# Embedding, attention and FFN tower: quarter loads of wk and wq, Gram-matrix variance, reciprocals on VectorE, new engine orders

**Trace summary.** How to read it: one execution, slowest core, us unless ns; L and a number is a source line. 1 busy time by engine, 2 the same in 40 slices (tenths; PEclk the granted TensorE clock), 3 DMA queues, 4 the chain that set the end, 5 groups by cost and what they waited for, 6 DMA issues and landing times.

```text
span 130.1 us, 2070 instructions; the slowest of 8 cores (128.1 to 130.1 us)
## 1 busy us (share of the span) xinstructions
PE 109.0 (84%) x641; PEld 68.6 (53%) x641; DVE 75.3 (58%) x167; ACT 72.5 (56%) x217; POOL 82.8 (64%) x88
## 2 busy tenths in 40 slices
...
GB/s 25 84 134 131 226 272 331 341 295 320 280 302 307 292 328 317 320 315 292 248 307 353 203 27 158 131 200 0 161 0 26 215 5 0 0 0 3 81 0 81
DMA packets 14486, 23.13 MB, mean 178 GB/s; under 512 B 1440, under 2 KB 6560, under 8 KB 14476
## 3 DMA queue, kind: packets, MB, share of 16 engines
...
q10 hardware_dynamic: 768, 0.03, 0.3%
...
...
## 4 chain that ended last, share of the span: by engine, by line
PE 64%; DVE 12%; POOL 7%; ACT 6%; issue 4%; DMA 4%; SPq 1%; ACTq 0%; DVEq 0%; POOLq 0%
PE scores L701 8%; PE bank L741 6%; PE bank L677 5%; ACT probs L404 5%; PE scores L757 4%; PE scores L758 4%; DMA emb_w<-tok_b 4%; PE bank L773 4%; PE bank L774 4%; PE bank L758 3%; PE bank L757 3%; PE scores L657 3%; POOL w_lo L337 3%; PE bank L709 3%; PE scores L677 3%
## 5 line engine op out<-in xcount | busy, mean ns | idle before, releaser
L404 ACT ACTIVATE probs<-scores,neg_max 128x256 f32<-128x256 f32 x64 | 29.5, 481 | 8.7 <-DVE neg_max L512 7.7
L337 POOL TENSOR_TENSOR w_lo<-w,w_hi 128x512 fp32r<-128x512 f32 (+1 forms) x24 | 28.3, 1200 | 0.0
L512 DVE TENSOR_REDUCE neg_max<-scores 128x4 f32<-128x1024 f32 x16 | 19.3, 1219 | 7.7 <-PE scores L701 7.7
L701 PE MATMUL scores<-k_split,q_all 64*128 64x512 f32 x64 | 19.1, 677 | 4.9 <-ACT probs L404 4.6
L523 DVE SCALAR_TENSOR_TENSOR probs<-probs,ratio 128x256 f32<-128x256 f32 x32 | 19.0, 634 | 0.4
L331 POOL TENSOR_TENSOR ratio<-sums,minus_one 128x2 f32<-128x2 f32 x16 | 12.2, 762 | 9.6 <-ACT probs L404 9.4
L404 ACT ACTIVATION_READ_ACCUMULATOR probs<-scores,neg_max 128x1 f32 x64 | 13.7, 214 | 0.0
L409 ACT ACTIVATE d_t<-bank 128x512 f32<-128x512 f32 x16 | 9.6, 602 | 4.7 <-PE bank L709 4.7
L709 PEld LDWEIGHTS bank<-ident,probs 128*128 128x128 f32 x64 | 8.0, 156 | 8.1 <-issue 4.5
L709 PE MATMUL bank<-ident,probs 128*128 128x128 f32 x64 | 11.5, 302 | 0.9 <-ACT d_t L409 0.7
L757 PE MATMUL scores<-w_lo,q_t 128*128 128x512 f32 (+1 forms) x28 | 11.1, 398 | 0.0
...
## 6 DMA issues: line engine op xcount, KB each, us to landing
...
```

The lines of the kernel that those rows point to most:

```text
L337: pool.tensor_tensor(low, raw, high.bitcast(F32), ALU.subtract).then_inc(lo_ok, 1)
L404: activation(probs[:, n % SLOTS, a, :], b[0][:, a * T:(a + 1) * T], ACT.Exp, bias=neg_max[:, n, a:a + 1], accum_out=sums[:, n, a:a + 1]).t ...
L512: vec.tensor_reduce(neg_max[:, 2 * n:2 * n + 2, :].rearrange("p u a -> p (u a)"), scores[n % 2][:, :].rearrange("p (a t) -> p a t", a=4), ...
L701: last = matmul(b[s][:, :], q_all[rows, c, y, i * P:(i + 1) * P], k_split[rows, c, :, :].rearrange("p a t -> p (a t)"), start=True, stop=True)
```

**Old kernel.**

- time, median of 3 runs: 132.45 us (132.33 to 133.17)
- span of the profiled execution, slowest core: 130.1 us (cores: 128.1 to 130.1)
- PE (TensorE) busy: 109.0 us, 84%
- POOL (GpSimd) busy: 82.8 us, 64%
- DVE (VectorE) busy: 75.3 us, 58%
- ACT (ScalarE) busy: 72.5 us, 56%
- bytes moved by DMA: 23.13 MB, mean 178 GB/s
- chain that ended last: PE 64%, DVE 12%, POOL 7%, ACT 6%, issue 4%, DMA 4%

**Reference program.**

```python
def tower(x, emb, W, b, Wq, Wk, Wv, Wo, lq1, lk1, lq2, lk2, subln, w13, w2, norm_w):
    h = (emb[x] @ W + b) * sqrt(512)                 # x: (8, 256), emb: 12500 x 75
    n = layernorm(h)                                 # (h - mean) / sqrt(var + 1e-5)
    q, k = ((n @ w.T).reshape(B, T, 16, 2, 16) for w in (Wq, Wk))
    v = (n @ Wv.T).reshape(B, T, 16, 32)
    p1 = softmax(q[..., 0, :] @ k[..., 0, :] * 0.25) # for each of 16 heads
    p2 = softmax(q[..., 1, :] @ k[..., 1, :] * 0.25)
    lam = exp(sum(lq1 * lk1)) - exp(sum(lq2 * lk2)) + LAMBDA_INIT
    a = p1 @ v - lam * (p2 @ v)
    a = a * rsqrt(mean(a * a) + 1e-5) * subln * (1 - LAMBDA_INIT)   # per head
    h = h + a.reshape(B, T, 512) @ Wo.T
    xq = quant(layernorm(h))                         # s = 127 / max|x|; clip(round(x * s)) / s
    x1, x3 = split(xq @ w13.T)                       # 2 x 1408
    gated = relu(x1) ** 2 * x3
    inner = gated * rsqrt(mean(gated ** 2) + 1e-5) * norm_w
    return h + quant(inner) @ w2
```

**Change tried.**

- wq and wk are loaded and multiplied in column pieces of 128, 128 and 256 in place of two halves of 256. The first piece of each is loaded ahead of the wait for the gather. Before, this was the first half of wq.
- The variance of the first layernorm comes from the Gram matrix of the centred embedding weights (GR, YV: 76 x 76) and no longer from the 512-wide embedded tokens. The embedded tokens (EM) are computed near the end of attention. 1/std is spread by a matmul (RV) and multiplied into the turned rows; before, the rows were scaled and turned afterwards.
- The reciprocals of the softmax sums move from GpSimd to a VectorE reciprocal. All of k's splitting by masks is on VectorE; before, GpSimd did half of it.
- All six multiplications by norm_w are on GpSimd (two were on VectorE). Two of the 16 evictions DT, the centring and scaling of the second half and one of the six scalings ahead of the second rounding move to VectorE.
- The converting loads HI no longer wait for wv. The first two are issued ahead of the first layernorm's power, the third waits for 4 mixes and the sixth for 18.
- 34 warm-ups stand first on TensorE; before, 20 stood behind the turning of the embedding weights. The list of fillers is empty (it had 19 matmuls). Banks and all four orders are new.

```diff
--- before.py
+++ after.py
-WARM_UPS = 20
-HALF = D // 2
...
+WARM_UPS = 34
+COLS = [(0, P), (P, P), (2 * P, 2 * P)]
+COLS_OF = [COLS, COLS, [(0, D // 2), (D // 2, D // 2)]]
+PIECE_OF_CHUNK = [0, 1, 2, 2]
...
-AV_BANKS = [5, 6, 5, 6, 5]
-DVE_RESTS = ()
-DVE_NORM_W = ((1, 1), (1, 2))
+AV_BANKS = [7, 6, 5, 3, 7]
+DVE_CENTRES = (1,)
+DVE_SCALES = ((1, 0),)
+BY_ACT = [(i, part) for i in range(TT) for part in range(len(PARTS)) if (i, part) not in DVE_SCALES]
 W2_PIECES = [(0, 3), (3, 6), (6, 8), (8, KF)]
...
-PE_ORDER = [('ET', 0), ('WU', 0), ('VT', 0), ('GW', (0, 0, 0)), ('EM', 0), ('GW', (0, 0, 1)), ('EM', 1), ('GW', (1, 0, 0)), ('GW', (1, 0, 1)), ('GW', (0, 1, 0)), ('VS', 0), ('GW', (0, 1, 1)), ('QK', 0), ('QK', 1), ('S', 0), ('S', 1), ('GW', (1, 1, 0)), ('GW', (1, 1, 1)),
...
-POOL_ORDER = [('LN', 0), ('LN', 1), ('HI', 0), ('RS', 0), ('HI', 1), ('HI', 2), ('RS', 1), ('HI', 3), ('HI', 4), ('HI', 5), ('RS', 2), ('QE', 2), ('QE', 3), ('RS', 3), ('LO', (0, 0)), ('LO', (0, 1)), ('LO', (0, 2)), ('RS', 4), ('RS', 5), ('LO', (0, 3)), ('LO', (1, 0)), ('LO', (1, 1)), ('RS', 6), ('LO', (1, 2)), ('RS', 7), ('MS', 0), ('LO', (1, 3)), ('RS', 8), ('RS', 9), ('LO', (2, 0)), ('LO', (2, 1)), ('LO', (2, 2)), ('RS', 10), ('LO', (2, 3)), ('LO', (3, 0)), ('LO', (3, 1)), ('RS', 11), ('RS', 12), ('MS', 1), ('LO', (3, 2)), ('RS', 13), ('LO', (3, 3)), ('LO', (4, 0)), ('RS', 14), ('HI2', 0), ('RS', 15), ('LO', (4, 1)), ('MS', 2), ('HI2', 1), ('L1', 0), ('LO', (4, 2)), ('LO2', 0), ('MS', 3), ('LO2', 1), ('MS', 4), ('HI2', 2), ('LO2', 2), ('LO', (4, 3)), ('LO', (5, 0)), ('LO', (5, 1)), ('LO', (5, 2)), ('L1', 1), ('LO', (5, 3)), ('LO2', 3), ('HI2', 3), ('G3', (0, 0)), ('LO2', 4), ('LO2', 5), ('G3', (0, 1)), ('LO2', 6), ('LO2', 7), ('G3', (0, 2)), ('G3', (1, 0)), ('I1', 0), ('LO2', 8), ('LO2', 9), ('I1', 1), ('LO2', 10)]
-FILL = {('AV', 0): 2, ('DT', 2): 2, ('SQ', 1): 1, ('U3', (1, 2, 0)): 1, ('DT', 3): 1, ('S', 9): 1, ('U3', (0, 0, 0)): 1, ('SQ', 3): 4, ('S', 11): 1, ('AV', 4): 2, ('DT', 4): 1, ('SQ', 0): 1, ('S', 10): 1}
...
+PE_ORDER = [('WU', 0), ('ET', 0), ('VT', 0), ('GR', 0), ('GW', (1, 0)), ('YV', 0), ('GW', (0, 0)), ('RV', 0), ('GW', (1, 1)), ('QK', 0), ('GW', (0, 1)), ('S', 0), ('QK', 1), ('S', 1), ('GW', (1, 2)), ('S', 2), ('GW', (0, 2)), ('S', 3),
...
+POOL_ORDER = [('HI', 0), ('HI', 1), ('LN', 0), ('GO', 4), ('HI', 2), ('LO', (0, 0)), ('HI', 3), ('LO', (0, 1)), ('LO', (0, 2)), ('LO', (0, 3)), ('LO', (1, 0)), ('LO', (1, 1)), ('MS', 0), ('LO', (1, 2)), ('HI', 4), ('LO', (1, 3)), ('GO', 18), ('HI', 5), ('LO', (2, 0)), ('LO', (2, 1)), ('MS', 1), ('LO', (2, 2)), ('LO', (2, 3)), ('LO', (3, 0)), ('HI2', 0), ('LO', (3, 1)), ('LO', (3, 2)), ('HI2', 1), ('LO', (3, 3)), ('LO', (4, 0)), ('MS', 2), ('LO', (4, 1)), ('L1', 0), ('MS', 3), ('LO', (4, 2)), ('LO', (4, 3)), ('MS', 4), ('LO', (5, 0)), ('LO2', 0), ('LO2', 1), ('LO2', 2), ('HI2', 2), ('LO', (5, 1)), ('HI2', 3), ('L1', 1), ('LO2', 3), ('LO', (5, 2)), ('G3', (0, 0)), ('LO', (5, 3)), ('LO2', 4), ('LO2', 5), ('G3', (0, 1)), ('G3', (0, 2)), ('I1', 0), ('LO2', 6), ('LO2', 7), ('G3', (1, 0)), ('LO2', 8), ('G3', (1, 1)), ('LO2', 9), ('G3', (1, 2)), ('I1', 1), ('LO2', 10)]
+G_ORDER = [n for kind, n in PE_ORDER if kind == "GW"]
+BY_DVE = set(DVE_ORDER)
+
+
+def by_dve(jobs):
+
+    return sum(1 for job in jobs if job in BY_DVE)
+FILL = {}
 
...
-            def load_half(m, src, half):
-                cols = slice(half * HALF, (half + 1) * HALF)
-                sp.dma_start(wqkv[:, m, :, cols], src.rearrange("(k p) e -> p k e", p=P)[:, :, cols]).then_inc(w_in[m][half], 16)
-
-            load_half(0, wq_t, 0)
+            def load_piece(m, src, piece):
+                c0, w = COLS_OF[m][piece]
+                sp.dma_start(wqkv[:, m, :, c0:c0 + w], src.rearrange("(k p) e -> p k e", p=P)[:, :, c0:c0 + w]).then_inc(w_in[m][piece], 16)
+
+            load_piece(1, wk_t, 0)
+            load_piece(0, wq_t, 0)
             for i in range(TT):
                 sp.wait_ge(gathered[i], 16)
-            load_half(1, wk_t, 0)
-            load_half(0, wq_t, 1)
-            load_half(1, wk_t, 1)
-            for half in range(2):
-                load_half(2, wv_t, half)
+            for piece in (1, 2):
+                load_piece(1, wk_t, piece)
+                load_piece(0, wq_t, piece)
+            for piece in range(2):
+                load_piece(2, wv_t, piece)
...
-                    rsqrt(rstd[:, n:n + 1], var_eps[:, n:n + 1], 1, var_ok, n + 1, rstd_ok)
+                    rsqrt(rstd[:, :], var_eps[:, :], TT, var_ok, 1, rstd_ok)
+                elif kind == "GO":
+                    pool.wait_ge(mixed_ok, n)
                 elif kind == "MS":
                     i, c0, chunks = NORMS[n]
                     heads = slice(c0 * HC, (c0 + chunks) * HC)
                     rsqrt(rms[:, i, heads], ms[:, i, heads], chunks * HC, ms_ok, n + 1, rms_ok)
-                elif kind == "QE" and n >= 2:
-                    pool.wait_ge(masks_ok, 3)
-                    pool.wait_ge(k_all_ok, n - 1)
-                    for a in range(2):
-                        pool.tensor_scalar(k_split[:, n, a, :], k_all[:, :], half_mask[:, a:a + 1], None, ALU.mult).then_inc(k_split_ok, 1)
-                elif kind == "RS":
-                    pool.wait_ge(exp_ok, 4 * (n + 1))
-                    us = slice(2 * n, 2 * n + 2)
-                    pool.tensor_tensor(ratio[:, us], sums[:, us, 1], minus_one[:, :], ALU.pow).then_inc(rs_ok, 1)
...
                 elif kind == "HI":
-                    pool.wait_ge(w_in[2][1], 16)
                     pool.dma_start(w13_piece(w13_hi, n), w13_piece(w13_t.rearrange("(k p) f -> p k f", p=P), n)).then_inc(hi_in[n], 16)
...
-                elif kind == "VS":
-                    act.wait_ge(vs_turned, 1)
-                    activation(vs_t[:, :, :], b[0][0:E1, 0:T].rearrange("p (i t) -> p i t", i=TT), ACT.Copy).then_inc(vs_t_ok, 1)
+                elif kind == "GR":
+                    act.wait_ge(gram_done, 1)
+                    activation(gram[:, :], b[0][0:E1, 0:E1], ACT.Copy).then_inc(gram_ok, 1)
                 elif kind == "HE":
-                    act.wait_ge(var_ok, n + 1)
+                    act.wait_ge(emb_done, n + 1)
                     activation(h[:, n, :], b[0][:, :], ACT.Copy, scale=ROOT_D).then_inc(h_ok, 1)
...
                 elif kind == "LN":
-                    dve.wait_ge(emb_done, n + 1)
-                    step(vec.bn_stats(stats[:, n, :], bank[FIXED_BANKS["EM", n]][:, :]))
-                    step(vec.bn_aggr(mv[:, n, :], stats[:, n, :]))
-                    vec.tensor_scalar(var_eps[:, n:n + 1], mv[:, n, 1:2], float(D), EPS, ALU.mult, ALU.add).then_inc(var_ok, 1)
+                    dve.wait_ge(quad_done, 1)
+                    dve.wait_ge(floor_ok, 1)
+                    step(vec.tensor_tensor(squares[:, :, 0:E1], b[0][:, 0:TT * E1].rearrange("p (i e) -> p i e", i=TT), vecs[:, :, :], ALU.mult))
+                    vec.tensor_reduce(var_eps[:, :], squares[:, :, :], AX.X, ALU.add).then_inc(var_ok, 1)
                 elif kind == "VS":
-                    for i in range(TT):
-                        dve.wait_ge(rstd_ok, i + 1)
-                        vec.tensor_scalar(vs[:, i, :], vecs[:, i, :], rstd[:, i:i + 1], None, ALU.mult).then_inc(vs_ok, 1)
+                    dve.wait_ge(rstd_spread, 1)
+                    vec.tensor_tensor(vs_t[:, :, :].rearrange("p i t -> p (i t)"), b[0][0:E1, 0:T], vec_t[:, :, :].rearrange("p i t -> p (i t)"),
+                                      ALU.mult).then_inc(vs_t_ok, 1)
                 elif kind == "VE":
                     dve.wait_ge(v_done, n + 1)
                     vec.tensor_copy(v[:, n, :], b[0][:, :]).then_inc(v_ok, 1)
                 elif kind == "QE":
...
                 elif kind == "QE":
                     dve.wait_ge(masks_ok, 3)
                     dve.wait_ge(k_done, n + 1)
-                    if n < 2:
-                        for a in range(2):
-                            vec.tensor_scalar(k_split[:, n, a, :], b[1][:, 0:T], half_mask[:, a:a + 1], None, ALU.mult).then_inc(k_split_ok, 1)
-                    else:
-                        need(dve, k_split_ok, 2 * n if n > 2 else 0)
-                        vec.tensor_copy(k_all[:, :], b[1][:, 0:T]).then_inc(k_all_ok, 1)
+                    for a in range(2):
+                        vec.tensor_scalar(k_split[:, n, a, :], b[1][:, 0:T], half_mask[:, a:a + 1], None, ALU.mult).then_inc(k_split_ok, 1)
                 elif kind == "LM" and n == 0:
...
                 elif kind == "RT":
-                    dve.wait_ge(rs_ok, n + 1)
+                    dve.wait_ge(exp_ok, 4 * (n + 1))
                     us = slice(2 * n, 2 * n + 2)
+                    step(vec.reciprocal(ratio[:, us], sums[:, us, 1]))
                     vec.scalar_tensor_tensor(out=ratio[:, us], in0=sums[:, us, 0], scalar=neg_lam[:, 0:1], in1=ratio[:, us],
                                              op0=ALU.mult, op1=ALU.mult).then_inc(rt_ok, 1)
...
```

(113 more changed lines are left out.)

80 lines of the change are left out of this document (39 added, 41 removed), and 12 rows, old and new, of tables (FIXED_BANKS, mixed).

**Effect.** Slower: a run takes 4.6% more time than it did.

The changed kernel takes 139.0 us (median of 4 runs, 138.09 to 141.78) against 132.46 us: the ratio is 1.046, with a 95% interval of 1.043 to 1.050. It is slower by 6.5 us in these medians. The profiled execution has a span of 137.4 us on its slowest core.

The account below looks back on a forecast made before the run. TensorE was taken as the limit before the first scores, partly by its order, and in the FFN. The terms gave 132.45 - 6 - 2.5 - 1 + 0.5 = 123.45 us; predicted 123.5 us, between 120.3 and 128.0 us.

Parts of the forecast that it names:

- an earlier start: Ahead of the first scores: 34 warm-ups first, rows turned near 10 us, scores near 16.5 us, 6 us earlier.
- 2.5 us in attention: In attention: reciprocals no longer queue on GpSimd, fillers and late power steps leave, VectorE takes added jobs; 2.5 us won net.
- 1 us in the FFN: In the FFN, TensorE's own time: the new order of its end and shorter chains win about 1 us.
- DMA term: At the loads: converting loads share the DMA with the wk, wq and wv pieces, costing 0.5 us.
- The rival in the prediction: In attention: VectorE sets the pace, TensorE's clock falls, growth exceeds 6 us, about 134 us; slower by over 1%: 0.03.
- VectorE's part: In attention, within the slower case of about 134 us: VectorE sets the pace of all 16 steps.
- The clock's part: In attention, within the slower case of about 134 us: without fillers TensorE's clock falls below 0.89.

**Why the prediction was wrong.**

The prediction was 123.5 us, the sum of 6 us from an earlier start, 2.5 us in attention and 1 us in the FFN, less 0.5 us for converting loads that share the DMA. Measured were 139.0 us. The start is here the first scores, attention the stretch from there to the turning of the first rounded rows, and the FFN what follows to the end; their lengths are medians of the eight cores.

**The main cause: the two converting loads of w13, 2 MB, issued right behind the gather.** They took the DMA from the pieces of wk and wq that the first scores need. The changed kernel starts its scores at 27.1 us, the kernel before at 21.2 us. With only these loads put back behind wv, the changed kernel starts them at 16.7 us and took 129.5 us in one run. The kernel before with only these loads moved ahead starts them at 29.6 us in place of 21.2 and takes 140.4 us, a ratio of 1.066 (1.059 to 1.072). So the step of the prediction that failed is its DMA term: it was set at 0.5 us and measured 27.1 - 16.7 = 10.4 us. TensorE waited 5.3 to 7.4 us on each core for the second piece of wk, which on core 2 was issued at 10.25 us and was there at 22.43 us (us in total, times, longest):

```profile
PE bank L669 <- DMA weights<-wk_t: 6.7, 1, 6.7
```

The term was set without a look at what the loads would stand ahead of. Two windows of the kernel before (length, then busy PE, PEld, DVE, ACT, POOL, granted PE clock, DMA share, GB/s) told beforehand that the DMA had no free time between 13 and 22.5 us:

```profile
13.00:18.00 5.00, 5.00 (x20) 3.03 (x19) 1.87 (x5) 1.24 (x3) 0.57 (x1) 1.00 0.95 249
18.00:22.50 4.50, 4.50 (x24) 3.25 (x22) 1.81 (x7) 1.59 (x5) 0.56 (x1) 1.00 1.01 302
```

At 255 GB/s, the rate of the changed kernel while TensorE waited, 2 MB take about 8 us, an estimate. On core 2 the load of wk's second piece took 12.1 us from issue to landing beside the converting loads and 3.5 us without them. From its issue at 10.25 us to 15.0 us the queue of the converting loads moved 1.04 MB and the queue of wk and wq nothing; between 11 and 14 us the latter moved at most 0.01 MB on every core. From 15.0 to 22.4 us they moved 0.83 and 1.09 MB. On the way in which the DMA shares itself out, the Trainium skill, DMA: Bandwidth & Descriptors, section Queues, rings and completion order, says that each DMA engine takes turns between the queues that have work. The trace shows both queues moving data only from about 15 us on; why the second one moved nothing for nearly 5 us before that stays open.

**The clock added to the wait.** TensorE's clock was granted at 0.53 between 18.0 and 22.5 us, where TensorE had nothing to do. From the wk product behind the wait to the first scores it was 0.50, and this stretch took 5.30 us; with the loads behind wv it was 1.00, and the same work took 2.74 us. So about 2.6 of the 10.4 us are the clock.

**The start without these loads came where it was forecast.** The prediction had the gathered rows turned near 10 us and the scores near 16.5 us. The rows were turned at 10.06 us, and with the loads behind wv the scores started at 16.7 us. The warm-ups were over at 6.9 us and not at 9 to 9.5, and TensorE then waited 2.56 us for the gather, so it was the gather and not the warm-ups that set the 10 us. The gain of the earlier warm-ups, of the quarter pieces and of the Gram variance together is 21.2 - 16.7 = 4.5 us, against 6 us predicted; the base was taken from the slowest core, at 22.4 us, where the median core is at 21.2 us.

**Attention went the other way, the second step that failed.** The prediction took 2.5 us off; it takes 66.2 us in place of 63.0, and 67.7 us with the loads behind wv. The term counted VectorE's waits for GpSimd's powers and its added jobs (the 16 reciprocals at 3.7 us; they took 2.5), and not how GpSimd's low parts slow the work that VectorE already had. In the kernel before, a power stood after at most three low parts; in the new list up to five run in one row. VectorE's mixes and ratios (a ratio is the factor -lambda * sum1 / sum2) read two tensors from SBUF, and they are slow or stand still while GpSimd computes low parts:

```profile
43.55 6.59 POOL L286 TENSOR_TENSOR w_lo<-w,w_hi 128x512 fp32r<-128x512 f32 x5
...
43.61 1.30 DVE L475 SCALAR_TENSOR_TENSOR ms<-sums 128x8 f32<-128x8 f32 x1
...
45.62 2.18 DVE L469 SCALAR_TENSOR_TENSOR probs<-probs,ratio 128x256 f32<-128x256 f32 x2
...
76.46 5.22 DVE L469 SCALAR_TENSOR_TENSOR probs<-probs,ratio 128x256 f32<-128x256 f32 x4
```

The first two of these groups of VectorE take 0.15 us and 0.88 us when GpSimd is still, and four mixes in a row 1.67 us. With the low parts of w13 left out, attention takes 56.0 us in the changed kernel with the loads behind wv, and 58.0 us in the kernel before: the low parts cost 67.7 - 56.0 = 11.7 us and 63.0 - 58.0 = 5.0 us. So the added work of VectorE is not what lengthens attention, and without low parts the changed attention is the shorter one by 2 us; the collisions take it back more than twice over. The Trainium skill, SBUF — State Buffer, section Who interferes with whom, has it that a VectorE instruction with two SBUF inputs contends with a GpSimd instruction that reads SBUF. The runs agree: the mix went from 0.48 us without low parts to 0.63 us in the kernel before and 0.69 us in the changed one, while the maxima, with one input, stayed at 1.22 us. What makes the new lists meet more often, the missing powers between the low parts or the waits for mixes that push the low parts together, was not taken apart.

**The rival in the prediction** had VectorE set the pace and, without fillers, TensorE's clock fall below 0.89, so that attention grows by more than 6 us, for about 134 us. Attention grew by 3.2 us. VectorE's part came true in part: its busy time in attention rose from 49.0 to 57.6 us, with the collisions in it. The clock's part did not: over attention it was granted at 0.94, and at 0.95 in the kernel before. It falls behind stretches in which TensorE has less to do, with fillers (the kernel before, first fence) and without (the changed kernel, second fence, behind the four slow mixes):

```profile
46.00:52.00 6.00, 3.17 (x27) 1.45 (x25) 4.77 (x7) 3.69 (x15) 5.17 (x5) 0.93 1.12 324
52.00:58.00 6.00, 6.00 (x21) 3.25 (x21) 4.02 (x10) 3.98 (x15) 4.51 (x5) 0.50 1.11 317
```

```profile
76.00:82.00 6.00, 3.60 (x42) 1.64 (x41) 5.96 (x9) 2.87 (x11) 4.90 (x6) 1.00 0.54 136
82.00:88.00 6.00, 5.92 (x31) 2.99 (x31) 4.81 (x15) 4.01 (x12) 1.92 (x3) 0.72 0.50 131
```

The changed kernel with fillers was not tried.

**Moving the reciprocals** was not priced by itself. With them as powers on GpSimd again, at places chosen by hand, the kernel with the loads behind wv took 154.3 us, and VectorE waited 25.8 us for them; in the kernel before, with its own places, this wait was 3.7 us.

**The FFN** gave 2.0 us (45.0 to 43.0 us from the first turned rounding to the end) where 1 us was predicted. Its new order was not tried alone.

The sum of what was measured: +5.9 us at the start (-4.5 of the new start, +10.4 of the loads), +3.2 us in attention, -2.0 us in the FFN, 7.1 us in the cores' spans, against 6.5 us in the times. Even with the DMA term as small as forecast the time would have been missed: with the loads behind wv the 129.5 us are 2 us under the kernel before beside it and not 9, mostly because of attention.
